# Bit-linear stage: per-block turned maxima in place of maxima over blocks, four blocks rounded by GpSimd, and a reordered joint of the two halves

## The diff under test

`top_of` and its buffer are gone. `highest` now turns every silu output block of a half (4 transposes of 112 columns' weights each) and VectorE takes the absolute maximum of the turned block from PSUM, 16 times in all; bf_peak has 8 entries per token. In TensorE's queue `highest(half, j - 2)` follows `up(half, j)`. GR goes from 5 to 4. Around the joint of the halves, `turned` comes a block later, `diagonal(0)` and `spread_copied` come earlier in ScalarE's queue, `spread(0)` comes earlier in TensorE's, and the first four blocks of the down projection start within half 1.

```diff
--- before.py
+++ after.py
@@ -1806,8 +1806,7 @@
                 hs = sb("bf_hs", [128, FC, T])
                 hr = sb("bf_hr", [128, 4, HALF], I32)
                 hq = sb("bf_hq", [128, FC, T], BF16)
-                top = sb("bf_top", [128, 2, HALF])
-                peak = sb("bf_peak", [S, B, 2])
+                peak = sb("bf_peak", [S, B, FC])
                 spread_0 = sb("bf_spread_0", [128, HALF])
                 gp = sb("bf_gp", [128, 2, HALF])
                 nought = sb("bf_nought", [128, S], BF16)
@@ -1841,7 +1840,6 @@
                 dg = sem("bf_dg")
                 r_ps = sem("bf_r_ps")
                 hr_out = sem("bf_hr_out")
-                top_out = sem("bf_top_out")
                 spread_out = sem("bf_spread_out")
                 gp_out = sem("bf_gp_out")
                 gq_out = sem("bf_gq_out")
@@ -1859,7 +1857,7 @@
                     return slice(half * HALF, (half + 1) * HALF)
 
 
-                GR = 5
+                GR = 4
 
                 def nth(half, j):
                     return FC * half + j - GR
@@ -1942,15 +1940,15 @@
                         for half in range(2):
                             middle(half, 0)
                             middle(half, 1)
+                            if half:
+                                diagonal(0)
                             for j in range(FC):
                                 if j + 2 < FC:
                                     middle(half, j + 2)
                                 if half == 0 and j == 5:
                                     upper()
                                 silu(half, j)
-                                if half and j == 1:
-                                    diagonal(0)
-                                if half and j == 2:
+                                if half and j == 0:
                                     spread_copied()
                         diagonal(1)
                         for j in range(GR, FC):
@@ -1994,21 +1992,16 @@
                             v.scalar_tensor_tensor(conv[:, n % 3, :, 0:S - 1], u[:, :, 1:S], cw[:, j, 2:3],
                                                    conv[:, n % 3, :, 0:S - 1], ALU.mult, ALU.add).then_inc(c_right, 1)
 
-                        def top_of(half, part, first, end):
-
-                            dve.wait_ge(s_out, FC * half + end)
-                            v.tensor_reduce(top[:, part], hs[:, first:end, columns(half)].rearrange("p j t -> p t j"), AX.X, ALU.max,
-                                            apply_absolute_value=True).then_inc(top_out, 1)
-
-                        def highest(half, part):
-                            dve.wait_ge(a_ps, half + part + 1)
-                            v.tensor_reduce(peak[:, HB * half:HB * half + HB, part], pa[part][0:S, :].rearrange("p (b f) -> p b f", b=HB),
-                                            AX.X, ALU.max).then_inc(m_out, 1)
+                        def highest(half, j):
+                            n = FC * half + j
+                            dve.wait_ge(a_ps, n + 1)
+                            v.tensor_reduce(peak[:, HB * half:HB * half + HB, j], pa[n % 2][0:S, :].rearrange("p (b f) -> p b f", b=HB),
+                                            AX.X, ALU.max, apply_absolute_value=True).then_inc(m_out, 1)
 
                         def token_scale(half):
-                            dve.wait_ge(m_out, 2 * half + 1)
+                            dve.wait_ge(m_out, FC * half + FC)
                             bs = slice(HB * half, HB * half + HB)
-                            scales(1, bs, peak[:, bs, 0:half + 1], 1).then_inc(a_out, 1)
+                            scales(1, bs, peak[:, bs], 1).then_inc(a_out, 1)
 
                         def rounded(half, j):
                             m = nth(half, j)
@@ -2030,17 +2023,18 @@
                             taps(0, j)
                             if j == 1:
                                 last_scales()
+                            if j >= 2:
+                                highest(0, j - 2)
                         lower()
-                        top_of(0, 0, 0, FC)
+                        for j in range(FC - 2, FC):
+                            highest(0, j)
+                        token_scale(0)
                         for j in range(FC):
                             taps(1, j)
-                            if j == 0:
-                                highest(0, 0)
-                                token_scale(0)
-                        top_of(1, 0, 0, FC - 2)
-                        top_of(1, 1, FC - 2, FC)
-                        highest(1, 0)
-                        highest(1, 1)
+                            if j >= 2:
+                                highest(1, j - 2)
+                        for j in range(FC - 2, FC):
+                            highest(1, j)
                         token_scale(1)
                         for j in range(GR, FC):
                             rounded(0, j)
@@ -2072,18 +2066,20 @@
                                                             stop=k + part == 2)
                             last.then_inc(u_ps, 1)
 
-                        def highest(half, part):
-                            pe.wait_ge(top_out, half + part + 1)
-                            if half and part == 0:
-                                pe.wait_ge(m_out, 1)
-                            for i in range(HB):
-                                last = nc.tensor.transpose(pa[part][0:S, i * 128:(i + 1) * 128], top[:, part, i * S:(i + 1) * S], ident[:])
+                        def highest(half, j):
+                            n = FC * half + j
+                            pe.wait_ge(s_out, n + 1)
+                            if n >= 2:
+                                pe.wait_ge(m_out, n - 1)
+                            for i, b in enumerate(batches(half)):
+                                last = nc.tensor.transpose(pa[n % 2][0:S, i * 128:(i + 1) * 128], hs[:, j, b * S:(b + 1) * S],
+                                                           ident[:])
                             last.then_inc(a_ps, 1)
 
                         def spread(half):
                             pe.wait_ge(dg, half + 1)
                             if half:
-                                pe.wait_ge(m_out, 3)
+                                pe.wait_ge(m_out, 2 * FC)
                             nc.tensor.matmul(pr[half][:, 0:HALF], ones[0:S, :],
                                              diag[:, HB * half:HB * half + HB].rearrange("p b s -> p (b s)"),
                                              start=True, stop=True).then_inc(r_ps, 1)
@@ -2117,22 +2113,25 @@
 
                         for j in range(FC):
                             up(0, j)
-                            if j == 5:
+                            if j == 6:
                                 turned()
+                            if j >= 2:
+                                highest(0, j - 2)
+                        for j in range(FC - 2, FC):
+                            highest(0, j)
                         for j in range(FC):
                             up(1, j)
                             if j == 2:
-                                highest(0, 0)
-                            if j == 4:
                                 spread(0)
-                        down_first(0)
-                        down_first(1)
-                        highest(1, 0)
-                        down_first(2)
-                        highest(1, 1)
-                        down_first(3)
+                            if j >= 2:
+                                highest(1, j - 2)
+                            if j >= 6:
+                                down_first(j - 6)
+                        for j in range(FC - 2, FC):
+                            highest(1, j)
+                            down_first(j - FC + 4)
                         spread(1)
-                        for j in range(4, FC):
+                        for j in range(GR, FC):
                             down_first(j)
                         for j in range(FC):
                             down_last(j)
```

## What the kernel has to compute

```python
def act_quant(x):
    scale = 127.0 / jnp.clip(jnp.max(jnp.abs(x), axis=-1, keepdims=True), 1e-05)
    return jnp.clip(jnp.round(x * scale), -128, 127) / scale

def bit_linear(x, w):
    xq = x + jax.lax.stop_gradient(act_quant(x) - x)
    wq = w + jax.lax.stop_gradient(weight_quant(w) - w)
    return jnp.einsum('bsd,hd->bsh', xq, wq)

h = bit_linear(x, w1)                                              # (8, 112, 1024)
h = depthwise_conv1d(h.transpose(0, 2, 1), conv_w, conv_b)         # 3 taps along S
h = h.transpose(0, 2, 1)
h = jax.nn.silu(h)
return bit_linear(h, w2)                                           # (8, 112, 256)
...
x = x + _L1_ffn_ref(_layernorm(x, axis=-1), L1_ffn_w1, L1_ffn_conv_w, L1_ffn_conv_b, L1_ffn_w2)
```

## The kernel as it stood

| what | value |
|---|---|
| median of 3 runs | 638.29 us |
| the profiled execution's own time; its span | 635.03 us; 633.3 us |
| last stage: first matmul of `up` to the end of the span | 574.45 to 633.3 us |
| VectorE busy, 570 to 620 us | 42.26 of 50 us |
| TensorE busy, 570 to 620 us | 30.24 of 50 us |
| granted TensorE clock, 574 to 580; 580 to 590; 590 to 595 us | 0.50; 1.00; 0.66 |
| granted clock, 596 to 598; 598 to 603; 604 to 610 us | 0.75; 0.50 to 0.54; 1.00 |
| granted clock, 614 to 616 us | 0.50 |
| one side tap on VectorE (16 of each of two) | 680 and 674 ns |
| end of the scale chain of half 1 on VectorE | 619.00 us |

### One profiled run, no edit

One profiled execution on the slowest core, in us unless ns is written; L12 is line 12 of the kernel. 1 busy time (PEld: TensorE's weight loads), 2 busy tenths in 40 slices (PEclk: granted clock), 3 DMA queues, 4 the chain that ended last, 5 costly groups with the idle time before them and its releaser, 6 DMA issues. The chain is left out here.

```text
span 633.3 us, 14611 instructions
## 1 busy us (share of the span) xinstructions
PE 538.1 (85%) x5264; PEld 460.8 (73%) x5264; DVE 366.0 (58%) x1114; ACT 361.5 (57%) x859; POOL 194.2 (31%) x285
## 2 busy tenths in 40 slices
PE   3899999999977249999999996688999999977565
PEld 2777778888765149999999996667878888756344
DVE  3667666757664811131223103589778877866986
ACT  2678778878764003333222333378788787865544
POOL 2032535335314251111122002621333544424071
PEclk9989999999999559999999998899999999997778
DMA  6472012110201996766755523320201110000001
GB/s 164 141 201 80 27 50 75 52 50 8 73 2 31 331 374 193 278 178 210 258 167 173 166 79 87 110 85 9 93 2 51 51 51 2 3 2 1 1 0 59
DMA packets 33529, 62.79 MB, mean 99 GB/s; under 512 B 4162, under 2 KB 24467, under 8 KB 33332
## 3 DMA queue, kind: packets, MB, share of 16 engines
q1 hardware_dynamic: 29716, 47.97, 23.5%
q0 software_dynamic: 2928, 10.75, 5.8%
q10 hardware_dynamic: 816, 3.15, 1.3%
HBM read 51.11 MB, written 10.75 MB: 98 GB/s over the span
## 5 line engine op out<-in xcount | busy, mean ns | idle before, releaser
L1576 ACT ACTIVATE ex_h_t<-ex_h,b_e 128x128 f32<-128x128 f32 x168 | 48.0, 368 | 125.7 <-PE ex_h L1760 125.7
L1166 PEld LDWEIGHTS a_ring<-ident,w_all 112*125 112x125 f32 x768 | 88.7, 188 | 23.7 <-issue 12.7
L1166 PE MATMUL a_ring<-ident,w_all 112*125 112x112 f32 x768 | 100.1, 280 | 6.4 <-ACT w_all L626 6.3
L634 ACT ACTIVATE w_all<-a_ring 125x448 f32<-125x448 f32 x128 | 62.8, 542 | 45.0 <-PE a_ring L1166 45.0
L1760 PE MATMUL ex_h<-ex_xg_t,w_s 128*128 128x128 f32 x672 | 80.2, 279 | 0.3 <-issue 0.3
L1760 PEld LDWEIGHTS ex_h<-ex_xg_t,w_s 128*128 128x128 f32 x672 | 78.5, 195 | 0.5 <-issue 0.5
L869 DVE TENSOR_REDUCE a_mx<-a_s 112x2 f32<-112x750 f32 x64 | 59.6, 931 | 30.4 <-PE a_s L1157 30.4
L1779 PE MATMUL ex_y<-w_all,ex_h_t 128*128 x336 | 75.9, 379 | 0.0
L876 DVE CUSTOM_DVE_ANT_0 w_all<-a_s,mask_sb 112x375 f32<-112x375 f32 x128 | 65.4, 544 | 16.5 <-PE a_ring L36 10.9
L626 ACT ACTIVATE w_all<-w_all,a_shift 112x375 f32<-112x375 f32 x128 | 69.7, 601 | 6.6 <-DVE a_shift L881 4.8
L1682 DVE TENSOR_TENSOR ex_y_sb<-ex_y,b_all 128x256 f32<-128x256 f32 x21 | 8.9, 425 | 104.9 <-PE ex_y L1779 104.7
(11 more groups left out here) (304 smaller groups left out, 818.0 us busy)
## 6 DMA issues: line engine op xcount, KB each, us to landing
w_s<-in_L_ffn_W SPq DMA_DIRECT2D x18, 1024.0 KB, 5.5
w_all<-in_L_ffn_W SPq DMA_DIRECT2D x8, 1024.0 KB, 11.7
ct_dram<-a_ct SPq DMA_DIRECT2D x8, 752.0 KB, 4.4
a_ct<-ct_dram POOLq DMA_DIRECT2D x8, 752.0 KB
w_s<-in_L_ffn_W ACTq DMA_DIRECT2D x3, 1024.0 KB, 10.9
w_all<-in_ctx SPq DMA_DIRECT2D x8, 375.0 KB
y_slots<-ex_y_sb SPq DMA_DIRECT2D x21, 128.0 KB, 1.7
w_ud<-in_L_ffn_w SPq DMA_DIRECT2D x2, 1024.0 KB, 9.4
```

Of the source, the lines that this page charges most:

```text
L634: a.activation(et[:, t % 2, kc], bank("et", t, kc)[0:KP, 0:4 * S], ACT.Copy)\
L1166: last = nc.tensor.transpose(bank("et", t, kc)[0:KP, r * S:(r + 1) * S], es[:, t % 2, r, kc * KP:(kc + 1) * KP], ident[0:S, 0:S])
L1576: last = a.activation(h_t[:, i % 2, f], hb[i % 2][:, f * 128:(f + 1) * 128], ACT.Gelu, bias=b1_e[:, i % 2, f:f + 1])
```

## Expected

The last stage, before bound mostly by VectorE, would be bound by a loop through the queues: scales 5 us later, half clock about 3 us, tail 0.3 us; sum 8 us slower, 646.0 us, range 641.0 to 653.0 us.

## On the chip

The edit cost 1.5% of the run time.

The changed kernel takes 646.40 us, the median of 5 runs (644.06 to 647.02), against 637.61 us for the kernel before, measured beside it. The ratio is 1.0147 with a 95% interval of 1.0108 to 1.0185, so the kernel is slower by 8.8 us.

The account below looks back on a forecast made before the run.

Parts of the forecast that it names:

- The main cause: Last stage: the new queue order closes a loop once per block, so up, middle, silu and the four transposes can't overlap.
- The pace of the loop: Last stage, up through transposes: about 3.0 us a block at full clock, about 4.0 us at half clock.
- The prediction's own four terms: Full clock, per block: up about 0.9 us (1.08 with start), middle 0.65 to 0.72, silu 0.57, four transposes 0.65 to 0.75.
- The term that was mis-sized: TensorE's clock: a quarter of the twelve loop blocks at half clock, since TensorE is busy about half the time; about 3 us.
- The scales of half 1: End of half 1's scales near 624 us instead of 619.0, 5 us later, before about 3 us for half clock.
- The work itself: VectorE in the last stage: long maxima removed, 13 turned maxima added; by its work alone a gain of about 3 us.
- The tail: After the scales: nearly as before, with one more block through VectorE and ScalarE, 0.3 us.
- GpSimd's four blocks: GpSimd in the last stage: its four blocks end in time.
- The other side: Queues overlap, VectorE's 2.0 us a block sets the pace, no wait at the joint: about 634 us; chance of faster 0.05.
- The joint: Between the halves of the last stage: its wait is gone in the case where VectorE sets the pace; no separate size given.

## Looking back

### Why the prediction was right, and which step of it was off

**The main cause.** The change made a loop out of queue order. TensorE has `up(j)`, then the transposes of block j - 2, then `up(j + 1)`. The transposes wait for `silu(j - 2)`, ScalarE runs that only behind `middle(j)`, and `middle(j)` waits for `up(j)`. Up, middle, silu and transposes thus run one after the other for every block. The trace of the changed kernel shows 2.75 us a block at full TensorE clock and 3.88 us at half clock, where two taps and the maximum need 1.90 us of VectorE. That this ring is the cause was shown by exchanging one pair of calls in ScalarE's queue, `silu(j)` ahead of `middle(j + 2)`, with all work in place: the time fell from 646.40 to 630.16 us, and middle to middle to 1.90 us. In the profiled executions 12.0 us of this lie in the last stage (66.9 to 54.9 us), more than the 8.0 us that the change had added to it; the rest lies ahead of the stage, where no instruction differs. Moving the transposes one block further behind instead gave 633.39 us. In the kernel before, which has no such ring, the same exchange gained nothing (640.85 us against 637.99 us).

**The pace of the loop** was forecast from durations in the old trace as about 3.0 us at full and 4.0 us at half clock, and measured 2.75 and 3.88 us. The prediction's own four terms add up to 2.8 to 2.9 us and were rounded up; on the chain `up` and the transposes take 0.83 and 0.65 us, `middle` 0.72 us, and `silu` adds only 0.47 us behind it. The Trainium skill, "TensorE: Matmul & The Clock Gate", section "Architectural detail: the array is 16× 32×32, not 1× 128×128", says that the queues of ScalarE and VectorE are strict first in, first out. The trace agrees for ScalarE: in the changed kernel the taps of block 2 ended at 585.79 us, and its `silu` started only at 589.92 us, 0.63 us after the start of `middle` of block 4, which stands ahead of it.

**The term that was mis-sized** is the clock. The prediction took a quarter of the loop blocks at half clock, about 3 us. In the profiled execution 4 of the 10 distances from middle to middle inside the loops were at half clock (3.87, 3.88, 3.87 and 3.69 us), which is 3 x 1.12 + 0.94 = 4.3 us over full clock. With TensorE's waits in half 0 filled by transposes that add nothing to the result, the four went down to 2.75 us, half 0 became 4.3 us shorter, and the median fell by 5.5 us to 640.86 us. So about half of the 8.8 us came with these four turns. Which blocks would run at half clock was a guess, and it came close. The two errors, a loop forecast too slow at full clock and too little half clock, partly cancelled. The scales of half 1 were forecast 8 us later in the stage and came 7.5 us later.

**The work itself** was forecast to shrink by about 3 us on VectorE. VectorE's busy time fell by 2.1 us, from 366.0 to 363.9 us, and nothing of it reached the end while the ring set the pace.

**The tail** behind the scales was forecast 0.3 us longer and is 0.57 us longer (14.31 to 14.88 us). GpSimd's four blocks were ready in time, as forecast: TensorE shows no wait for GpSimd in the last stage.

**The other side** was put at 634 us if VectorE set the pace. That case is what the exchanged pair makes true. Its stage is 4.0 us shorter than that of the kernel before (54.9 against 58.9 us), which from 638.29 us gives about 634 us, as forecast; the measured 630.16 us is lower still, which the stage does not account for. The stretch ahead of it, in which no instruction differs, was shorter in the profiled execution (572.90 against 574.45 us).

**The joint.** The prediction gave the reordered joint only the wait that it removes. Under the ring no more of it shows: with the turned maxima alone the stretch from the first `up` to the scales was 47.52 us in the profiled execution, with the whole change 52.00 us, and 4.3 us of the difference are the turns at half clock. With the pair exchanged the new joint and four blocks instead of five on GpSimd are worth 3.0 us of this stretch in the profiled executions (39.33 us against 42.32 us). About 1.9 us of that is a down projection that waits for GpSimd's third block ahead of the last transposes; GpSimd starts earlier with the new joint, and this wait is gone.

### What to carry to other kernels

Before an instruction is put between two others of an in-order queue, follow its wait through the other engines' queues: if that path comes back to the instruction just ahead of it, all engines on it run in series, whatever their busy shares. The sign in a profile is that each engine waits for its neighbour in a ring and none is busy; one exchanged pair or one block more of distance opens it. A change that loses this way may hold a good part: here the same edits with the pair exchanged are 6.9 us faster than the kernel before, 4.0 us of it in the stage itself.

### What the runs showed of the hardware that was not expected

In half 0 of the changed kernel TensorE's clock fell to its lower level among gaps of 1.28 us, with 1.5 to 2.6 us of work between them. The same gaps in half 1 of the same execution left it at 1.00 from 608 to 630 us, and with the turned maxima alone it stayed at 1.00 through both loops. With the gaps of half 0 filled down to 0.63 us it stayed at 1.00 there. At the lower level each turn of the ring is 1.1 us longer.

An instruction of VectorE's scale chain on 112x4 elements, which took 0.17 us in the kernel before, took 1.06 us in the kernel with the turned maxima alone and the pair exchanged. It ended at 620.28 us, and the instruction of GpSimd that ran beside it at 620.25 us. In the kernel before GpSimd was busy beside it too, so what decides it is open.

The stretch ahead of the stage, in which no instruction was changed, varied by 5 us between profiled executions.
